# Graph attention on one core: PSUM banks emptied one group earlier, and the value chain placed at the end of the preceding head

## What was changed

The evacuations of the preceding head's six banks move from the third and fourth group of a head (g = 2, 3) to the second and third (g = 1, 2). The chain of operations that makes the values of head h moves from behind the first AND of head h to the end of head h - 1, behind `combine`.

```diff
-                    if h and g >= 2:
-                        for b in (3 * g - 6, 3 * g - 5):
+                    if h and g in (1, 2):
+                        for b in (3 * g - 3, 3 * g - 2):
                             evacuate(h - 1, b)
                     adjacency(h, g)
-                    if h and g >= 2:
-                        evacuate(h - 1, 3 * g - 4)
+                    if h and g in (1, 2):
+                        evacuate(h - 1, 3 * g - 1)
                     if h == 0 and g == 0:
                         dve.wait_ge(seqp_ready, NT)
                         dve.wait_ge(seq_done, NT)
                         stage_values(0, slice(MOST, NT))
-                    if h and g == 0:
-                        stage_values(h, slice(0, NT))
                 if h:
                     combine(h - 1, slice(0, NT))
+                if h + 1 < H:
+                    stage_values(h + 1, slice(0, NT))
                 if h == 1:
                     wout_peak()
```

## The computation

```python
seq = (x @ W_seq).reshape(N, H, DH)                       # N 2048, H 16, DH 32
score1 = jnp.einsum('nhd,d->hn', seq, a1)
score2 = jnp.einsum('nhd,d->hn', seq, a2)
scores = jax.nn.leaky_relu(score1[:, :, None] + score2[:, None, :], negative_slope=0.2)
scores = scores + (1.0 - adj)[None, :, :] * MASK_VAL
attn = jax.nn.softmax(scores, axis=-1)
hidden = jnp.einsum('hij,jhd->ihd', attn, seq).reshape(N, D_IN)
hidden = hidden @ W_out + b_out
```

## The kernel as it stood

| | |
|---|---|
| median of three runs | 622.81 us |
| the profiled execution: its time, its span | 620.84 us, 619.0 us |
| TensorE matmul busy | 567.2 us (92%) |
| VectorE busy | 528.5 us (85%) |
| ScalarE busy | 484.3 us (78%) |
| mean granted TensorE clock | 0.983 |
| TensorE, masks times values (L1105), busy and idle before | 367.8 us, 22.4 us |
| VectorE, AND with the adjacency (L843), 64 of them | 146.4 us, 2288 ns each |
| VectorE, own masks (L835), 75 of them | 95.0 us, 1280 ns each |
| VectorE, evacuations (L853), 96 of them | 46.9 us, 517 ns each |

### One profiled run, no edit

The page is one execution under the profiler, slowest core; times in us unless marked ns, Lnnn a source line. Parts: engine busy times, 40 slices in busy tenths (PEclk is TensorE's granted clock), DMA queues, the critical chain, the costliest instruction groups (busy, mean ns, idle before and its releaser), DMA issues.

```text
span 619.0 us, 21047 instructions
## 1 busy us (share of the span) xinstructions
PE 567.2 (92%) x9526; PEld 473.5 (76%) x9526; DVE 528.5 (85%) x651; ACT 484.3 (78%) x378; POOL 87.9 (14%) x159
## 2 busy tenths in 40 slices
PE   2899979797999998999999999998899789899997
PEld 2476549797999997999999999998899344444443
DVE  4779798999999999999999999999994589994321
ACT  2789999999999999999999989989400578875000
POOL 2553060000000000000004000000000455531000
PEclk9799999898999999999999999999999899999999
DMA  8877571020110221110120220110043000000312
GB/s 312 365 279 295 185 222 69 5 71 10 62 71 2 71 87 54 71 71 2 71 71 2 71 71 2 71 71 3 2 146 131 0 1 1 2 2 2 119 70 84
DMA packets 16377, 51.04 MB, mean 82 GB/s; under 512 B 5152, under 2 KB 5408, under 8 KB 13216
## 3 DMA queue, kind: packets, MB, share of 16 engines
q1 hardware_dynamic: 15904, 49.70, 21.8%
q10 hardware_dynamic: 384, 0.00, 0.0%
HBM read 45.36 MB, written 4.33 MB: 80 GB/s over the span
## 4 chain that ended last, share of the span: by engine, by line
ACT 42%; PE 27%; DVE 22%; issue 7%; POOL 1%; DMA 1%; DVEq 0%; ACTq 0%; POOLq 0%
ACT region L540 39%; PE bank L1122 9%; PE bank L1018 6%; DVE region L843 4%; PE bank L1105 4%; DVE region L835 4%; PE bank L1109 2%; DVE region L950 2%; DVE vparts L982 2%; DVE lnst L952 2%; DVE region L962 2%; DVE sums L853 1%; PE bank L1040 1%; PE bank L1028 1%; DMA region<-in_L_gnn_W_seq 1%
## 5 line engine op out<-in xcount | busy, mean ns | idle before, releaser
L1105 PE MATMUL bank<-vparts,region 128*128 128x132 f16 x4096 | 367.8, 222 | 22.4 <-DVE sums L853 19.3
L1105 PEld LDWEIGHTS bank<-vparts,region 128*128 128x128 fp8e4 x4096 | 364.4, 97 | 25.7 <-issue 25.1
L1109 PE MATMUL bank<-vparts,adjT 128*128 128x66 f16 x4096 | 367.2, 193 | 0.2 <-issue 0.2
L1109 PEld LDWEIGHTS bank<-vparts,adjT 128*128 128x128 fp8e4 x4096 | 363.7, 98 | 0.0
L540 ACT ACTIVATE region<-s1row,sharps 128x2048 fp8e4<-128x2048 f32 x181 | 343.7, 1996 | 4.8 <-DMA s1row<-s_rows 4.8
L843 DVE TENSOR_TENSOR region<-region,adjT 128x2048 uint32<-128x2048 uint32 x64 | 146.4, 2288 | 5.1 <-ACT region L540 3.8
L835 DVE TENSOR_SCALAR region<-s1row,negs 128x2048 uint8<-128x2048 f32 x75 | 95.0, 1280 | 0.0
L1122 PE MATMUL bank<-region,adjT 128*128 128x512 f16 x256 | 56.1, 379 | 0.0
L853 DVE TENSOR_REDUCE sums<-bank 128x198 f32<-128x396 f32 x96 | 46.9, 517 | 8.5 <-PE bank L1109 8.5
L1122 PEld LDWEIGHTS bank<-region,adjT 128*128 128x128 fp8e4 x256 | 25.1, 98 | 30.2
L1173 PE MATMUL bank<-wout,region 128*128 128x512 f16 x192 | 45.0, 385 | 0.0
(11 more groups left out here) (139 smaller groups left out, 525.1 us busy)
## 6 DMA issues: line engine op xcount, KB each, us to landing
region<-in_adj SPq DMA_DIRECT2D x8, 2048.0 KB, 9.3
s1row<-s_rows SPq DMA_DIRECT2D x16, 1024.0 KB, 4.8
s1row<-in_x SPq DMA_DIRECT2D x4, 1024.0 KB, 7.0
region<-in_x SPq DMA_DIRECT2D x4, 1024.0 KB, 9.7
out_x<-s1row SPq DMA_DIRECT2D x16, 256.0 KB, 2.0
region<-in_L_gnn_W_seq SPq DMA_DIRECT2D x1, 1024.0 KB, 5.6
vparts<-in_L_gnn_W_out SPq DMA_DIRECT2D x1, 1024.0 KB, 11.4
vparts<-in_L_gnn_weight SPq DMA_DIRECT2D x1, 1024.0 KB, 5.9
```

The source lines that it names most:

```text
L1105: pe.matmul(acc_bank(head, b)[:, q * HC:(q + 1) * HC], masks[:, head % SLOTS, key, tile], vparts[:, head % 2, key, :], start=key == 0 and ...
L1109: ins = pe.matmul(acc_bank(head, b)[:, q * HC + 2 * C:(q + 1) * HC], adjT8[:, key, tile], vparts[:, head % 2, key, 2 * C:HC], start=False, ...
```

## Expected

VectorE was taken to bound the attention (busy 46.52 of 47.00 us), with TensorE's lag paid once at its end. A 3.7 us earlier fourth bank, with perhaps 0.3 us in the first head, led to 622.8 - 3.9 = 618.9 us, range 616.5 to 622.2.

## Measured

The kernel now needs 0.98% less time.

The changed kernel takes 616.51 us (median of six runs, 615.18 to 618.32) against 622.52 us for the kernel before (six runs, 620.95 to 624.12). The ratio is 0.9902, 95% interval 0.9878 to 0.9927: faster by 1.0%, or 6.0 us, where 3.9 us was forecast. The profiled executions are 616.63 and 620.84 us, with spans of 614.8 and 619.0 us, so this pair is 4.2 us apart. That is less than the medians show, mostly because the profiled execution of the kernel before was 1.7 us shorter than its median.

A forecast was written before the change was run, and what follows sets the result against it.

The forecast's parts named there:

- The lag of TensorE: End of the attention: how far TensorE trails VectorE, shown by VectorE's 7.51 us idle before the next evacuation; paid once.
- The 3.7 us: Last head: fourth bank emptied earlier against VectorE's end, before one AND (2.2 us), one mask (1.2) and bank 5's evacuation (0.3).
- 1.3 us in each head: Attention before the change: TensorE waits for evacuations 19.3 us in 15 pieces, some 1.3 us per head.
- The change takes no work off VectorE, so the pace of the middle heads stays: Middle heads: VectorE, busy 46.52 of 47.00 us, keeps its work, about 23.4 us a head, so their pace is unchanged.
- a little for the first head: First head, where VectorE waits for ScalarE: the change may add 0.3 us.
- no wait beyond those of before: Head starts, value chain ahead of the next first AND: TensorE starts as that AND ends, with no wait beyond today's.
- The way to a slower kernel: Early heads: lower-clocked TensorE leaves banks unfilled, VectorE stands 1 us in each of five heads; 624 us; slower by over 0.5%: 0.06.

## Afterwards

### Why the prediction was right about the lag and wrong about the pace

**Main cause.** The kernel is faster by 6.0 us (622.52 to 616.51 us, ratio 0.9902) because the six evacuations, VectorE's operations that empty the preceding head's PSUM banks, stand one group (a quarter of a head) earlier in VectorE's list, which holds in each group the masks that VectorE makes and their AND with the adjacency. With the evacuations moved alone the kernel took 615.9 us (ratio 0.9894); with the value chain moved alone, 622.9 us (ratio 1.0005). Their move works in two ways, and the prediction saw the first one only.

**The lag of TensorE, paid once at the end: foreseen, size nearly right.** The forecast was that VectorE is full and sets the pace, that TensorE is the faster of the two and is held only by the evacuations, and that it therefore ends the attention 3.7 us earlier against VectorE's own end. Measured from the start of head 14's `combine` (the operation that turns a finished head's sums into its output) to the start of the last matmul of masks and values, the lag went from 14.85 us (463.95 to 478.8) to 11.62 us (462.18 to 473.8), by 3.2 us. With the sixth evacuation left late and the others moved, so that the second effect is off, the kernel took 619.1 us, ratio 0.9940. That it is the fourth evacuation that counts was not tried alone, but the chain of work that ended last shows it: after the change, it runs along VectorE up to the fourth evacuation in the last head and then along TensorE to the end of the attention. In the chain of waits of the kernel after (start us, us, what):

```profile
451.51 2.20 DVE region L843
453.71 0.48 DVE sums L853
454.18 1.20 DVE region L835
455.38 0.49 DVE sums L853
471.57 0.58 DVE sums L853
```

Between 455.9 and 471.6 the chain is TensorE's short matmuls, too short each to be among the longest pieces that are listed. The 3.7 us counted one small thing too much: the evacuation of the sixth bank, 0.3 us, stood between the fourth bank's and `combine` before the change as well as after it. From the fourth bank's evacuation to `combine` it was 3.48 us (460.47 to 463.95) and is 6.88 us (455.30 to 462.18), a move of 3.4 us. The lag fell by 0.2 us less than that because a pause of TensorE in the last head, put to no wait by the profile, was 0.36 us and not 0.20. The forecast's "1.3 us in each head" of waits for evacuations is a mean that few heads show: the 15 pieces lie in eight heads. In the last head of the kernel before, TensorE met the fourth evacuation with no idle time that the profile lists; it had last waited for one at 438.42.

**"The change takes no work off VectorE, so the pace of the middle heads stays": this step failed.** The work did stay the same, and the pace did not. `combine` reads the sums that the sixth bank's evacuation writes. Before the change the two stood side by side, and VectorE, full as it is, waited for its own result: 0.32 us from start to start, where the same evacuation followed by an independent mask takes 0.20 us. That is 0.13 us in each head (22.76 to 22.63 us and 23.96 to 23.82 us), 1.9 us over 14 heads, on the engine that sets the pace. With only this evacuation moved ahead of the AND in the kernel before, the kernel took 620.8 us (ratio 0.9959, 0.9933 to 0.9985), with the lag nearly as it was; with only this one put back in the changed kernel, 619.1 us. The trace of the kernel before had it: in its last head the other VectorE operations start 0.08 or 0.09 us before the end of the one ahead, while `combine`, at 463.95, starts 0.03 us after the end of the evacuation (463.63 for 0.29 us). The prediction had counted durations and not starts.

**The sum.** The forecast took 3.9 us off. It was the 3.7 us and a little for the first head, and the first head gave nothing: its `combine` starts at 127.54, 0.1 us later than before. In the two traces the attention's matmuls end 5.0 us earlier: 1.9 us by the shorter heads, less that 0.1 us, and 3.2 us by the lag. The span shrank by 4.2 us only, since what follows the last matmul took 141.0 us (614.8 - 473.8) against 140.2 us. In the window from 468 to 500 us, where TensorE passes from the attention to the output layers, the mean granted clock was 0.89 in this trace, 0.95 before, and 1.00 with the evacuations moved alone, where the rest took 139.3 us (614.1 - 474.8); whether the clock made these differences was not tested. The medians differ by 6.0 us (4.5 to 7.6 by the interval) and the two traces by 4.2 us. The trace of the kernel before is of an execution 1.7 us shorter than its median; why its executions differ so was not measured, so the parts named here add up to the traces and not to the 6.0 us. The timed kernels agree with the parts: 2.1 us for the sixth evacuation and 3.8 us for the others, each with an interval of about 1.5 us either way. The measured time stands at the low end of the range that was given (616.5 to 622.2 us).

**The value chain.** The forecast gave it no share of the gain, and that was right. It also expected no wait beyond those of before, and that was not so: past the first matmul, TensorE stood 6.6 us in three pieces for an AND in the changed kernel, where before it stood for none. The value chain is not the cause of these either, since with it put back TensorE stood 5.4 us in four pieces, in the same three heads and one more, for the values that then came behind the AND. All of these waits follow extra VectorE work that stands behind `combine`; with the smaller lag TensorE is there before VectorE is done, by up to 3.3 us at once. It makes this up in the heads that follow: the kernels took 616.5 and 615.9 us all the same, and both ended the attention with the smaller lag.

**The way to a slower kernel did not come.** The fear, priced at 624 us, was that VectorE would ask for banks that TensorE had not filled. VectorE's waits for full banks fell from 8.5 to 5.3 us, and all of them are at the end of the last head. The granted clock of TensorE in the first heads (110 to 140 us) was 1.00, not lower than the 0.94 of before.

### What to carry to other kernels

When one engine is full and a faster one follows it and is held by its releases, look for how far the other trails: here, releases that stood 3.4 us earlier in the full engine's list gave 3.2 us, once, at the end, and not in each of the 16 heads. And a reordering on a full engine is not free of effect on its pace: look at the starts of neighbours that depend on each other, and put an independent operation between them; 0.13 us in each of 14 heads was about a third of this gain. Try the parts of a change alone: here half of the diff, the value chain, did nothing.

### What the runs showed of the hardware

On VectorE, an operation that waits for the result of the one directly ahead starts about 0.03 us after that one's end (evacuation at 390.37 for 0.29 us, `combine` at 390.69; `combine` for 1.26 us, the next of its chain 1.29 us after its start). An operation that needs nothing of it starts about 0.1 us before its end (evacuation of 0.28 us, mask 0.20 us after its start; AND of 2.29 us at 387.12, `combine` at 389.32). For the same evacuation the difference is 0.12 us from start to start, and a mask of 1.28 us shows the same: 1.31 us to the start of an AND that waits for it (369.67 to 370.98 in the kernel before), 1.20 us to that of an evacuation that does not (379.99 to 381.19).

The Trainium skill, "VectorE: DVE Perf Modes", section "The DRAIN you can't avoid", states that the next operation does not start until the pipeline has emptied, and also that one which is not held starts earlier; the starts before the recorded end agree with the second. The section gives eight copies that took as long with a semaphore after each as with one after the last. Whether each of them waited for the one ahead it does not say; here such a wait costs 0.12 us, and the kernel with one evacuation moved away from its reader (ratio 0.9959) bears that out.
